# Sums of the second layer's operand made chunk by chunk during the first layer

**Profiler page.** One profiled execution on the slowest core, in us unless ns is written; L12 is line 12 of the kernel. 1 busy time (PEld: TensorE's weight loads), 2 busy tenths in 40 slices (PEclk: granted clock), 3 DMA queues, 4 the chain that ended last, 5 costly groups with the idle time before them and its releaser, 6 DMA issues.

```text
span 1597.1 us, 19978 instructions; the slowest of 8 cores (1582.8 to 1597.1 us)
## 1 busy us (share of the span) xinstructions
PE 1512.9 (95%) x7120; PEld 681.8 (43%) x7120; DVE 917.0 (57%) x823; ACT 487.7 (31%) x597; POOL 407.5 (26%) x214
## 2 busy tenths in 40 slices
PE   3899999899987999999999899999999999999899
PEld 1444444344432444444444344444444444444344
DVE  3238888788787453453453564694453453454753
ACT  0237988688510111111111000553111111211000
POOL 3001111100001332332333242331332332323331
PEclk9999999999997999999999899999999999999899
DMA  9952337422143112111133845101112111123852
GB/s 189 163 136 44 62 55 113 63 37 44 51 134 106 47 63 68 52 63 59 54 97 90 230 138 158 52 28 53 47 63 71 47 64 64 46 99 100 240 145 80
DMA packets 73024, 140.34 MB, mean 88 GB/s; under 512 B 5600, under 2 KB 45152, under 8 KB 72800
## 3 DMA queue, kind: packets, MB, share of 16 engines
q1 hardware_dynamic: 54208, 99.20, 19.3%
q0 software_dynamic: 16416, 31.47, 13.1%
q10 hardware_dynamic: 2304, 8.39, 1.3%
HBM read 120.96 MB, written 32.77 MB: 96 GB/s over the span
## 4 chain that ended last, share of the span: by engine, by line
PE 79%; DMA 6%; DVE 6%; issue 5%; ACT 2%; SPq 1%; POOL 1%; DVEq 0%; ACTq 0%; POOLq 0%
PE ps L555 56%; PE ps L476 6%; PE ps L449 5%; PE ps L581 5%; DMA wkp_sb<-w_kp 2%; PE ps L483 2%; PE ps L427 2%; DMA h_d<-st 1%; PE ps L419 1%; DMA accb<-acc_d 1%; DVE t_sb L1051 1%; PE ps L511 1%; DVE mem L903 1%; DMA wg<-k12t 1%; DMA accb<-x_fm 1%
## 5 line engine op out<-in xcount | busy, mean ns | idle before, releaser
L555 PE MATMUL ps<-h_sb,wg 128*128 128x512 f16 x1792 | 408.2, 381 | 11.7 <-DVE po L971 9.5
L555 PE MATMUL ps<-t_sb,ws 128*128 128x512 f16 x1280 | 294.4, 384 | 8.2 <-DVE accb L1073 8.2
L1272 POOL TENSOR_TENSOR ws<-wg,ws 128x2048 fp8e4<-128x2048 fp8e4 x40 | 153.7, 3841 | 527.6 <-DVE ws L1009 527.6
L1060 DVE TENSOR_TENSOR X<-ps,X 128x512 f32<-128x512 f32 x96 | 65.7, 684 | 380.0 <-PE ps L555 380.0
L555 PEld LDWEIGHTS ps<-h_sb,wg 128*128 128x128 fp8e4 x1792 | 175.8, 98 | 226.3 <-issue 17.5
L1267 POOL TENSOR_TENSOR ws<-wg 128x2048 fp8e4<-128x2048 fp8e4 x40 | 153.2, 3830 | 189.5 <-DVE wg L988 158.1
L555 PEld LDWEIGHTS ps<-t_sb,ws 128*128 128x128 fp8e4 x1280 | 126.2, 99 | 163.7 <-issue 16.0
L555 PE MATMUL ps<-t_sb,w 128*128 128x512 f16 x640 | 149.3, 388 | 8.0 <-DVE X L1060 7.7
L988 DVE TENSOR_SCALAR wg<-wg 128x1536 int32<-128x1536 int32 x40 | 143.9, 3598 | 10.2 <-DMA wg<-k12t 10.2
L555 PE MATMUL ps<-h_sb,ws 128*128 128x512 f16 x640 | 144.7, 379 | 1.8 <-ACT X L726 1.8
L726 ACT ACTIVATE X<-ps 128x512 f32<-128x512 f32 x96 | 57.4, 598 | 236.6 <-PE ps L555 210.0
(11 more groups left out here) (123 smaller groups left out, 1534.1 us busy)
## 6 DMA issues: line engine op xcount, KB each, us to landing
wg<-k12t SPq DMA_DIRECT2D x40, 768.0 KB, 5.1
h_d<-st SPq DMA_DIRECT2D x30, 384.0 KB, 2.8
w<-k12t SPq DMA_DIRECT2D x40, 256.0 KB, 5.4
xt<-x_tm SPq DMA_DIRECT2D x16, 512.0 KB, 14.3
acc_d<-ob SPq DMA_DIRECT2D x8, 1024.0 KB, 4.1
accb<-acc_d SPq DMA_DIRECT2D x16, 512.0 KB, 6.2
accb<-x_fm POOLq DMA_DIRECT2D x16, 512.0 KB, 8.3
out_fm<-accb ACTq DMA_DIRECT2D x16, 512.0 KB, 3.8
```

Source lines behind the costliest of these rows:

```text
L555: mm = e.matmul(ps, lhsT=w[:, kc, :], rhs=operand(nm, i, kc), start=(kc == 0 and nm in ("P1", "P2", "P5")), stop=(kc == 15), skip_group_ch ...
L1060: e.tensor_tensor(x[:], bank(key), x[:], op=ALU.add).then_inc(drained[U[key][1]], 1)
L1272: e.tensor_tensor(ws[g][:, 2, :], a12, ws[g][:, 0, :], op=ALU.subtract, saturate=False).then_inc(r_s34, 1)
```

**Starting point.**

| what | us |
|---|---|
| time, median of 3 (lowest to highest) | 1599.83 (1596.91 to 1723.27) |
| the profiled execution's own time | 1598.67 |
| its span, slowest core (cores 1582.8 to 1597.1) | 1597.1 |
| TensorE matmul busy | 1512.9 (95%) |
| VectorE busy | 917.0 (57%) |
| ScalarE busy | 487.7 (31%) |
| GpSimd busy | 407.5 (26%) |

**Task.**

```python
xn = layernorm(x)
x  = x + attn(xn) + ffn(xn)

def ffn(x):                     # k0, k1, k2 are boolean: weights of +1 and -1
    h = concatenate([x, -x])
    h = s0 * (h @ w(k0))        # 2048 -> 4096
    h = relu(h) * 2
    h = s1 * (h @ w(k1))        # 4096 -> 4096, "layer 1" of the kernel
    h = relu(h) * 2
    return s2 * (h @ w(k2))     # 4096 -> 1024, "layer 2" of the kernel
```

**Modification.** T1, T2 and T3 of layer 2's operand are made one chunk at a time, at the end of each period of layer 1, out of the chunk's fresh blocks. T1 stays on chip in a tile of its own (t1h), where the accumulator accb and the staging tiles used to be. T2, T3, B22 and B21 are stored per chunk to h2_d, which has four parts instead of three, and are reloaded around the first period of layer 2, T2 and T3 straight into their operand tiles: eight reloads instead of six. Only T4 is still made in batches, four instead of five. The accumulator accb moves into the part of h_sb that held B11 of layer 1; its rows of 1024 numbers then lie in four pieces of 256. The staging tiles become one for each part instead of two in turn. Some waits for the output DMAs go or move with the tiles. The diff, cut to its core:

```diff
@@ -273,8 +273,11 @@
     T3s = sb("t3_sb", [128, 16, 512], F16, O_XN)
     T4s = sb("t4_sb", [128, 16, 512], F16, O_RET + 16384)
     hk = sb("hk_sb", [128, 16, 512], F16, O_KQ)
-    st = [sb(f"st{i}", [128, 3, 512], F16, O_KQ + 24576 + 3072 * i) for i in range(2)]
-    accb = [sb(f"accb{i}", [128, GT], F32, O_KQ + 16384 + 4096 * i) for i in range(4)]
+    t1h = sb("t1h_sb", [128, 16, 512], F16, O_KQ + 16384)
+    st = [sb(nm, [128, 512], F16, off) for nm, off in zip(
+        ("st_t2", "st_c22", "st_c21", "st_t3"), (O_MISC, O_MISC + 1024, O_MISC + 2048, O_WV + 12288))]
+    acc_rows = sb("accb", [128, 32, 512], F32, O_H1)
+    accb = [acc_rows[:, 4 * t:4 * t + 4, 0:256] for t in range(4)]
 
     O_G = (O_WV, O_TMP + 10240)
     wg = [sb(f"wg{i}", [128, 3, 2048], FP8, O_G[i]) for i in range(2)]
...
@@ -393,7 +401,7 @@
         if nm == "P3":
             return h1[:, 16 + kc, 512:1024]
         if nm == "P5":
-            return h1[:, kc, 512:1024]
+            return h1[:, kc, 512:1024] if is_l1(i) else t1h[:, kc, :]
         return {"P6": T2s, "P7": T3s, "P4": T4s}[nm][:, kc, :]
 
     def pe_prog(e):
...
@@ -549,9 +557,19 @@
                                 e.wait_ge(r_c22, 16 * gr + 16)
                             else:
                                 emptied(e, ("P4", i - 1))
-                if first and nm in ("P5", "P6", "P7", "P4") and (gr, layer, kc) in sums_at:
-                    r = {"P5": r_t1, "P6": r_t2, "P7": r_t3, "P4": r_t4}[nm]
-                    e.wait_ge(r, sums_at[gr, layer, kc])
+                if first and l1 and nm in ("P5", "P6") and (gr, kc) in sums12_at:
+                    e.wait_ge(r_t1 if nm == "P5" else r_t2, sums12_at[gr, kc])
+                if first and not l1 and nm == "P5" and kc in (0, 15):
+                    e.wait_ge(r_h1, 16 * gr + 15 + kc // 15)
+                if first and not l1 and nm in ("P6", "P7"):
+                    if kc in (0, 8):
+                        e.wait_ge(d_rl[0 if nm == "P6" else 3, kc // 8], 16 * (gr + 1))
+                    elif kc == 15:
+                        e.wait_ge(r_h2 if nm == "P6" else r_h3, 16 * gr + 16)
+                if first and l1 and nm == "P7" and (gr, kc) in sums12_at:
+                    e.wait_ge(r_t3, sums12_at[gr, kc])
+                if first and nm == "P4" and (gr, layer, kc) in sums_at:
+                    e.wait_ge(r_t4, sums_at[gr, layer, kc])
                 mm = e.matmul(ps, lhsT=w[:, kc, :], rhs=operand(nm, i, kc),
                               start=(kc == 0 and nm in ("P1", "P2", "P5")),
                               stop=(kc == 15), skip_group_check=True)
...
@@ -730,26 +748,25 @@
             gr, j = i // NP, i % NP
             if nm == "C11":
                 emptied(e, ("P2", i))
-                if i == NP:
-                    e.wait_ge(d_out[2], 32)
-                    e.wait_ge(d_out[3], 32)
                 src, out, r = XT["X1", i % 2][:], hk[:, j, :], r_c11
             elif nm == "C12":
                 emptied(e, ("P3", i))
-                if 2 <= j < 15:
-                    n = (8 * gr if j % 2 == 0 else 7 * gr) + j // 2
-                    e.wait_ge(d_st[j % 2], 16 * n)
-                src, out, r = XT["X2", i % 2][:], st[j % 2][:, 0, :] if j < 15 else h1[:, 15, 512:1024], r_c12
+                src, out, r = XT["X2", i % 2][:], t1h[:, j, :], r_c12
             else:
                 emptied(e, ("P7", i))
-                src, out, r = XT["X5", i % 2][:], st[j % 2][:, 1, :] if j < 15 else h1[:, 31, 512:1024], r_c22
+                if j < 15 and i:
+                    e.wait_ge(d_st[1], 16 * (15 * gr + j))
+                    e.wait_ge(r_h2, 16 * gr + j)
+                src, out, r = XT["X5", i % 2][:], st[1][:] if j < 15 else h1[:, 31, 512:1024], r_c22
             e.activation(out, src, AF.Relu, scale=tcol("sgh")).then_inc(r, 1)
 
         def relu_c21(i):
             j = i % NP
             key = ("P4", i)
             full(e, key)
-            out = st[j % 2][:, 2, :] if j < 15 else h1[:, 31, 0:512]
+            if j < 15 and i:
+                e.wait_ge(d_st[2], 16 * (15 * (i // NP) + j))
+            out = st[2][:] if j < 15 else h1[:, 31, 0:512]
             e.activation(out, bank(key), AF.Relu, scale=tcol("sgh")).then_inc(drained[U[key][1]], 1)
 
         def out_dma(i, h):
...
@@ -774,6 +792,8 @@
             c0 = 2 * n + (16 if nm == "C22" else 0)
             t0 = 0 if nm == "C11" else 512
             emptied(e, ("z" + done, n))
+            if nm == "C11" and n % 2 == 0:
+                e.wait_ge(d_out[n // 2], 32)
             e.activation(h1[:, c0:c0 + 2, t0:t0 + 512], ZX[x][:], AF.Relu, scale=tcol("sg", 0)).then_inc(r, 1)
 
         e.wait_ge(r_acc, 32)
...
@@ -1009,45 +1029,59 @@
             e.tensor_tensor(ws[g][:, 0, :], wg[g][:, 2, :], wg[g][:, 0, :], op=ALU.subtract,
                             saturate=False).then_inc(r_s12, 1)
 
-        def sum_t1(gr, layer, kc0, kc1):
-            if layer:
-                if kc0 < 15:
-                    e.wait_ge(d_rl[0, kc0 // 8], 16 * (gr + 1))
-                    e.wait_ge(r_c11, 16 * gr + kc1)
-                else:
-                    e.wait_ge(r_c12, 16 * gr + 16)
-                b11 = hk[:, kc0:kc1, :]
-            else:
-                b11 = h1[:, kc0:kc1, 0:512]
+        def sum_t1(gr, kc0, kc1):
             b12 = h1[:, kc0:kc1, 512:1024]
-            e.tensor_tensor(b12, b12, b11, op=ALU.subtract).then_inc(r_t1, 1)
-
-        def sum_t2(gr, layer, kc0, kc1):
-            if layer:
-                if kc0 < 15:
-                    e.wait_ge(d_rl[1, kc0 // 8], 16 * (gr + 1))
-                else:
-                    e.wait_ge(r_c22, 16 * gr + 16)
-                full(e, ("P6", NP * gr + 15))
-            e.wait_ge(r_t1, sums_at[gr, layer, kc0])
+            e.tensor_tensor(b12, b12, h1[:, kc0:kc1, 0:512], op=ALU.subtract).then_inc(r_t1, 1)
+
+        def sum_t2(gr, kc0, kc1):
+            e.wait_ge(r_t1, sums12_at[gr, kc0])
             e.tensor_tensor(T2s[:, kc0:kc1, :], h1[:, 16 + kc0:16 + kc1, 512:1024], h1[:, kc0:kc1, 512:1024],
                             op=ALU.subtract).then_inc(r_t2, 1)
 
-        def sum_t3(gr, layer, kc0, kc1):
-            if layer:
-                full(e, ("P7", NP * gr + 15))
-            e.wait_ge(r_t2, sums_at[gr, layer, kc0])
-            b11 = hk[:, kc0:kc1, :] if layer else h1[:, kc0:kc1, 0:512]
-            e.tensor_tensor(T3s[:, kc0:kc1, :], T2s[:, kc0:kc1, :], b11, op=ALU.subtract).then_inc(r_t3, 1)
+        def next_t1(i):
+            j, n = i % NP, 16 * (i // NP) + i % NP + 1
+            e.wait_ge(r_c11, n)
+            e.wait_ge(r_c12, n)
+            e.tensor_tensor(t1h[:, j, :], t1h[:, j, :], hk[:, j, :], op=ALU.subtract).then_inc(r_h1, 1)
+
+        def next_t2(i):
+            gr, j = i // NP, i % NP
+            e.wait_ge(r_h1, 16 * gr + j + 1)
+            e.wait_ge(r_c22, 16 * gr + j + 1)
+            if j == 15:
+                full(e, ("P6", i))
+            elif i:
+                e.wait_ge(d_st[0], 16 * (15 * gr + j))
+            c22, out = (st[1][:], st[0][:]) if j < 15 else (h1[:, 31, 512:1024], T2s[:, 15, :])
+            e.tensor_tensor(out, c22, t1h[:, j, :], op=ALU.subtract).then_inc(r_h2, 1)
+
+        def next_t3(i):
+            gr, j = i // NP, i % NP
+            e.wait_ge(r_h2, 16 * gr + j + 1)
+            if j == 15:
+                full(e, ("P7", i))
+            elif i:
+                e.wait_ge(d_st[3], 16 * (15 * gr + j))
+            t2, out = (st[0][:], st[3][:]) if j < 15 else (T2s[:, 15, :], T3s[:, 15, :])
+            e.tensor_tensor(out, t2, hk[:, j, :], op=ALU.subtract).then_inc(r_h3, 1)
+
+        def t2_ready(gr, kc0, kc1):
+            e.wait_ge(d_rl[0, kc0 // 8], 16 * (gr + 1))
+            if kc1 == 16:
+                e.wait_ge(r_h2, 16 * gr + 16)
+
+        def sum_t3(gr, kc0, kc1):
+            e.wait_ge(r_t2, sums12_at[gr, kc0])
+            e.tensor_tensor(T3s[:, kc0:kc1, :], T2s[:, kc0:kc1, :], h1[:, kc0:kc1, 0:512],
+                            op=ALU.subtract).then_inc(r_t3, 1)
 
         def sum_t4(gr, layer, kc0, kc1):
             if layer:
-                if kc0 < 15:
-                    e.wait_ge(d_rl[2, kc0 // 8], 16 * (gr + 1))
-                else:
-                    emptied(e, ("P4", NP * gr + 15))
-                full(e, ("P4", NP * gr + 15))
-            e.wait_ge(r_t2, sums_at[gr, layer, kc0])
+                e.wait_ge(d_rl[2, kc0 // 8], 16 * (gr + 1))
+                emptied(e, ("P4", NP * gr + 15))
+                t2_ready(gr, kc0, kc1)
+            else:
+                e.wait_ge(r_t2, sums12_at[gr, kc0])
             e.tensor_tensor(T4s[:, kc0:kc1, :], h1[:, 16 + kc0:16 + kc1, 0:512], T2s[:, kc0:kc1, :],
                             op=ALU.subtract).then_inc(r_t4, 1)
 
...
@@ -1101,43 +1135,35 @@
             if j == 0:
                 if gr == 0:
                     for b in sum_batches(0, 0):
-                        sum_t3(0, 0, *b)
+                        sum_t3(0, *b)
```

(113 more changed lines are left out.)

**Outcome.** The kernel now needs 0.98% more time.

The kernel after takes 1614.89 us (median of 4 runs, 1612.92 to 1615.4), a ratio of 1.0098 to the kernel before, 95% interval 1.0086 to 1.011: about 15.6 us slower. (The ratio leaves disturbed runs of the kernel before out.)

The account below looks back on a forecast made before the run. TensorE's products of about 3.45 us set the pace, broken by hand-over waits. 3 us won per group at the second wait, 3 lost to the clock, 2 to 4 to the accumulator: about 2 us slower, 1602 us, range 1588 to 1617.

Parts of the forecast that it names:

- The most that could be won: Hand-over from layer 1 to layer 2: 16 us late in first group, about 12 in second; at most some 28 us.
- The first wait of the hand-over goes: Ahead of P4 of pair 15: P5 gets an on-chip operand, so this wait goes, about 9 us.
- What ends the second wait: Ahead of P4 of pair 16: accumulator load for pair 17 (14.32 us) and its addition of x (9.06 us) stay in order.
- P4 of pair 16 near 927 to 930 us as before: Hand-over: reloads start some 9 us earlier but 2 MB more costs about 8 us; 3 us won in each group.
- The low clock behind one longer wait: Hand-over, P4 of pair 16: low clock behind one longer wait, 3 us lost.
- The sums per chunk cost nothing: Layer 1 periods: 1.3 us of VectorE in a 24 us period in which it is half idle, no cost.
- Pieces of 1 KB slow the accumulator: Accumulating queue: 1.5 times its time, 2 us more per addition, 1 to 2 us wait for pairs 18 and 19.
- The way to the other side: Accumulator of pair 17 lands 6 us earlier in each group, reloads no longer colliding with stores: about 1588 us.

**Why the prediction was wrong.**

The main cause of the loss is more work put into two places that had no slack, and it was measured piece by piece. About 6.4 us come from one sum of the first period of layer 1, which stands ahead of the combining of P7: with that sum moved behind it alone, the kernel took 1604.44 us and the stretch up to the first hand-over went back from 392.1 to 385.7 us, 385.6 before. About 8.0 us come from 2 MB more of reloads in each hand-over (from P1 of pair 16 to P1 of pair 18): without the reloads of T3 the hand-overs fell from 63.8 and 62.3 us to 58.7 and 58.2 (before: 60.2 and 57.9), and the kernel took 1598.21 us. The remaining 0.7 us are small additions to the other two stretches. All these are medians of the cores. The kernel's own time fell by 8 and 14 us in the two experiments (ratios 1.0046 and 1.0008 against 1.0098); that is more than the 15.6 us together, so on the slowest core the two shares do not simply add. A kernel with both undone was not run.

**The most that could be won, some 28 us in the two hand-overs: too high.** It was read off the slowest core, where P4 of pair 16 started 50.8 us behind P1 of that pair in group 0. Ten products of 3.45 us make 34.5, and the medians of the cores are 46.3 and 44.0 us, so some 21 us were to be had.

**The first wait of the hand-over goes, as P5 finds T1 on chip, 9 us: right in kind.** P4 of pair 15 starts with no wait in the kernel after. The product behind it starts 13.8 us behind P1 of pair 16 in both groups, where the medians were 17.5 and 16.1: 3.7 and 2.3 us were won, and 9.2 only on the slowest core of group 0.

**What ends the second wait, the addition of x to the accumulator of pair 17, stays: wrong for the kernel before, and the first failed step.** There VectorE's own work ended that wait. Kernel before, slowest core, group 0:

```profile
909.73 4.69 DVE L1041 TENSOR_TENSOR t_sb<-t_sb,hk_sb 128x2048 f16<-128x2048 f16 x5
...
914.34 2.29 DVE L1003 TENSOR_TENSOR wg<-wg,w 128x2048 fp8e4<-128x2048 fp8e4 x1
916.73 2.29 DVE L1009 TENSOR_TENSOR ws<-wg 128x2048 fp8e4<-128x2048 fp8e4 x1
918.94 1.40 DVE L1073 SCALAR_TENSOR_TENSOR accb<-ps,tcols_sb,accb 128x512 f32<-128x512 f32 x2
...
919.96 6.26 PE L555 MATMUL ps<-t_sb,ws 128*128 128x512 f16 x16 [4.10 <-DVE accb L1073]
```

The batches of T3 and two weight sums keep VectorE busy up to 919.0, then it combines P6 of pair 16 and P1 of pair 17 without a pause, and TensorE's P7 of pair 16 has waited 4.10 us for the first of the two. x had landed at 917.89. On every core and in both groups this wait was 4.1 us, while the landing of x moved between 29.3 and 39.0 us behind P1 of pair 16. VectorE was idle for x in only 3 of the 16 hand-overs, by at most 0.87 us. But x had little slack: in the median it landed about 1 us before it was taken. The change took the T3 batches away, and with them the wait ahead of P7 of pair 16. In the kernel after x does end the wait, as predicted: VectorE was idle for it for 11.1 to 20.3 us, on every core. Behind x stand T4, the weight code and the combining of P7 on VectorE, in that order, so one wait of 11.65 us on core 0 stands ahead of P4 of pair 16.

**P4 of pair 16 near 927 to 930 us as before, 3 us won in each group: wrong.** The sum set an earlier start of the reloads against 2 MB at 260 GB/s, and took the two as even. The reloads of B22 and B21 were indeed issued about 7 us earlier, but the accumulator load behind all reloads was issued when it had been before (11.0 against 11.6 us behind P1 of pair 16 in group 0, 11.1 against 11.2 in group 1), and then took 5.7 and 6.0 us longer to land. P4 started 2.3 and 3.0 us later instead of 3 us earlier, so the term was mis-sized by about 5 to 6 us a group. With the reloads of T3 left out, the load landed nearly when it had before, and P4 started at 43.4 and 42.0 us against 46.3 and 44.0: about the gain that the prediction had, without the 2 MB.

**The low clock behind one longer wait, 3 us lost: wrong.** P4 of pair 16 did run slow, 5.2 us instead of 3.6. But in the kernel before P7 of pair 16 ran slow behind its own wait, 6.1 and 5.3 us. On core 0 the granted clock was 0.68 in that product before, and 0.71 in P4 of pair 16 after. What a hand-over lost beyond TensorE's idle time and fourteen products at full speed (48.4 us) fell from 3.6 to 2.0 us and from 3.2 to 1.9; its idle time rose from 8.2 to 13.5 us and from 6.7 to 12.1.

**The sums per chunk cost nothing: wrong, and the largest loss in one place.** They cost nothing that shows in a steady period. In the first one VectorE is some 4 us behind, since T3 and T4 of layer 1 are made there. So GpSimd's weight sum starts 0.05 us ahead of the T1 sum, which then takes 4.05 us instead of 0.41, and the combining of P7 waits behind it in program order. On core 0 TensorE waited 6.26 us instead of 2.09, and the product behind it took 5.72 us instead of 3.61: together 6.3 us, of 6.5 lost in the median. The Trainium skill, SBUF — State Buffer, section "SBUF: two separate sides", says that VectorE and GpSimd share a pair of ports as an exclusive lock for a whole instruction, also when the VectorE operation has two inputs in SBUF and the GpSimd operation reads SBUF. The trace agrees: the sum ended 0.28 us after the GpSimd instruction did, and the combining, which reads PSUM, took 0.68 us beside one.

**Pieces of 1 KB slow the accumulator, 2 us for each addition: too high.** From issue to landing the first addition of x of pair 17 took 9.9 and 9.1 us, against 9.3 and 8.7 in the kernel before. With whole rows of 4 KB it took 8.7 us, the kernel took 1614.67 us, and the hand-overs were no shorter (64.6 and 64.7 us), though there the loads were also issued later. The accumulating queue's time rose from 13.1% to 13.9% of the span, far from 1.5 times.

**The time, 1602 us: too low.** The measured 1614.89 us lies inside the range of 1588 to 1617, but by the width of the range and not by the sum: a change of about 2 us was forecast and one of 15.6 us came, of which 6.5 us stood in the sum at nothing.

The way to the other side, an accumulator that lands 6 us earlier, did not happen. Even forced, by loading it and adding x ahead of all reloads, with the T1 sum moved too, it gave 1600.53 us: the weights of pair 17 became a transfer that TensorE waited for. What would be left with four or fewer reloads was not tried.

**What to carry to other kernels.**

When a batch on one engine is traded for bytes, ask what the stage that takes the bytes has to spare: here VectorE was relieved in a stage in which the page shows 273 and 297 GB/s (230 and 240 before), and 2 MB more came back as a hand-over 4 us longer in each group. Moving transfers to the front won a part of the waits back, and others then came late. A transfer in a chain of waits has not held anything up unless the engine behind it was idle for it: in the kernel before, x landed about 1 us ahead of its use, and it became the wait only when it came later. An instruction added in a loop is to be looked at in its first and last periods as well as in a steady one, and put behind what the next engine waits for. Read the distance between two events on all cores before sizing a gain from the slowest one.

**What the runs showed of the hardware that was not expected.**

- A VectorE sum of 128x512 f16 in SBUF takes 0.41 us alone. It took 4.05 us when it started 0.05 us behind a GpSimd tensor operation of 3.82 us. In the kernel after, the T1 sum starts 0.01 us ahead of that operation in the median and then takes 0.41 us; 3 of the 32 on each core were slow. The T2 sum behind it has a mean of 2.2 us.
- The pieces into which a row is cut on the SBUF side, 1 KB or 4 KB, made little difference to a load of 512 KB in a stage with full queues: 19.9 and 18.4 us from issue to landing against 18.1 and 18.1, the latter issued some 2 us later. GpSimd's issue of an accumulating DMA rose from 0.87 to 1.28 us.
- An accumulating DMA issued into queued reloads took 20.6 us from issue to use, one issued behind them 9.8 us. Issued 12.3 us earlier, counted from P1 of pair 16 on the same core, it landed only 1.5 us earlier.
